# Local attention with its mix turned, its products in row halves, and the division moved to GpSimd

**Profile.** The page is one execution under the profiler, slowest core; times in us unless marked ns, Lnnn a source line. Parts: engine busy times, 40 slices in busy tenths (PEclk is TensorE's granted clock), DMA queues, the critical chain, the costliest instruction groups (busy, mean ns, idle before and its releaser), DMA issues. The chain is left out here.

```text
span 2085.4 us, 52503 instructions
## 1 busy us (share of the span) xinstructions
PE 1863.5 (89%) x20373; PEld 1362.1 (65%) x20373; DVE 1667.8 (80%) x2496; ACT 1373.8 (66%) x2231; POOL 1209.2 (58%) x996
## 2 busy tenths in 40 slices
PE   4176679999999999998999999999999999999994
PEld 2144446777776767776777776777766777677774
DVE  7986578888887888887888887888887888888874
ACT  3033457777776777776777776777776777777763
POOL 2214376666666666665566664666666666666641
PEclk7588999999999999999999999999999999999997
DMA  0002022222222222222223222223222222222220
GB/s 26 11 0 84 1 57 65 65 59 76 72 69 65 62 59 76 64 71 72 52 60 84 72 61 59 59 62 87 72 52 68 60 79 72 63 72 53 60 60 21
DMA packets 95123, 124.23 MB, mean 60 GB/s; under 512 B 27916, under 2 KB 42192, under 8 KB 94928
## 3 DMA queue, kind: packets, MB, share of 16 engines
q1 hardware_dynamic: 94928, 121.55, 23.0%
HBM read 20.03 MB, written 1.05 MB: 10 GB/s over the span
## 5 line engine op out<-in xcount | busy, mean ns | idle before, releaser
L1427 POOL TENSOR_TENSOR local_roped<-local_roped,local_turned 128x1024 f32<-128x1024 f32 x192 | 454.1, 2365 | 166.0 <-DVE local_roped L1484 150.9
L1420 POOL TENSOR_TENSOR local_turned<-local_normed,local_tables 128x512 f32<-128x512 f32 x384 | 500.4, 1324 | 0.1
L1418 POOL TENSOR_TENSOR local_hold_p<-all_zero 128x1 f32<-128x1 f32 x192 | 117.5, 612 | 470.0 <-DVE local_normed L1478 464.4
L1107 PE MATMUL psum<-front_wqkv,local_xs_t 128*128 128x512 f32 x768 | 370.3, 605 | 1.5 <-DVE local_probs L1526 0.8
L1472 DVE TENSOR_REDUCE local_sums<-local_squares 128x16 f32<-128x1024 f32 x192 | 233.3, 1215 | 167.3 <-ACT local_squares L1313 167.3
L1351 ACT COPY front_k_t<-psum 64x1024 f32<-64x1024 f32 x192 | 193.1, 1006 | 102.7 <-PE psum L1120 101.6
L1484 DVE TENSOR_TENSOR local_roped<-local_normed,local_tables 128x1024 f32<-128x1024 f32 x192 | 238.5, 1242 | 12.4 <-DVE local_normed L1478 4.2
L1116 PE MATMUL psum<-front_wqkv,local_xs_t 128*128 128x512 f32 x384 | 201.0, 605 | 52.3 <-DVE local_hid_t L1489 42.8
L1478 DVE TENSOR_TENSOR local_normed<-psum,local_rnorm 128x1024 f32<-128x1024 f32 x192 | 231.0, 1203 | 9.5 <-ACT local_rnorm L1320 9.5
L1388 ACT COPY local_q_t<-psum 128x1024 f32<-128x1024 f32 x96 | 97.2, 1013 | 208.9 <-PE psum L1120 208.9
L1313 ACT ACTIVATE local_squares<-psum 128x1024 f32<-128x1024 f32 x192 | 196.4, 1023 | 56.7 <-PE psum L1107 54.4
(11 more groups left out here) (207 smaller groups left out, 3224.4 us busy)
## 6 DMA issues: line engine op xcount, KB each, us to landing
front_v_span<-local_v_rows SPq DMA_DIRECT2D x576, 128.0 KB, 2.4
front_v_span<-local_v_rows SPq DMA_DIRECT2D x380, 64.0 KB, 2.0
front_wqkv<-in_L_ffn_Wqkv SPq DMA_DIRECT2D x18, 512.0 KB, 3.6
front_wo<-in_L_ffn_Wo SPq DMA_DIRECT2D x6, 512.0 KB, 4.8
front_w<-in_L_ffn_W SPq DMA_DIRECT2D x6, 341.0 KB
rwkv_xin<-in_L_attn_x SPq DMA_DIRECT2D x2, 512.0 KB, 4.1
all_rotary<-in_rotary SPq DMA_DIRECT2D x1, 1024.0 KB, 6.3
out<-final_y SPq DMA_DIRECT2D x2, 512.0 KB, 3.2
```

The costliest lines, as they stand in the source:

```text
L1107: mm = pe.matmul(dst[:, c:c + 512], xs_t[:, t.s, 0:P], wqkv[:, part * INNER + c:part * INNER + c + 512], start=True, stop=True)
L1420: pool.tensor_tensor(heads(turned[:])[:, :, half:half + HALF], heads(normed[:, which, t.s, :])[:, :, HALF - half:HEAD_DIM - half], tab[:, ...
L1427: pool.tensor_tensor(roped[:, which, t.s, :], roped[:, which, t.s, :], turned[:], ALU.add).then_inc(roped_done, 1)
```

**Starting point.**

| what | before |
|---|---|
| time, median of 3 runs (lowest to highest) | 2085.36 us (2080.61 to 2086.12) |
| profiled execution, its time and span | 2087.21 us, 2085.4 us |
| mean granted TensorE clock | 0.961 |
| busy over the span: TensorE products | 1863.5 us (89%) |
| TensorE weight loads (beside the products) | 1362.1 us (65%) |
| VectorE | 1667.8 us (80%) |
| ScalarE | 1373.8 us (66%) |
| GpSimd | 1209.2 us (58%) |

**Task.**

```
q = l2norm(x @ Wq) * q_scale;  k = l2norm(x @ Wk) * k_scale;  v = x @ Wv      # inner size 1024
q = rotary(q) * scale;  k = rotary(k) / scale
# a window of 32 queries sees its own 32 keys and the 32 before it
sim  = einsum('bhwie,bhwje->bhwij', q, k2) * 8;  sim = where(mask, -max, sim)
attn = softmax(sim, -1)                                                      # rows of 64
out  = einsum('bhwij,bhwje->bhwie', attn, v2)                                # the mix
x    = out @ Wo + x                                                          # then the feed-forward
```

**Patch.** The turned mix: the values are the stationary operand and the turned probabilities stream past them, so the mixed tile comes out of PSUM already turned; the step's turning of the mixed rows is gone, and ScalarE copies the mixed tile from PSUM to o_t. The output weights are loaded in a matching order, by four transfers in place of one. Row halves: the products q·k and the mix use 64 of the 128 rows, one head at a time, with 64 columns streaming for q·k and 32 for the mix; the keys need no zeros, and one copy of 128 partitions writes them in place of two of 64. `claim` is a product of one column ahead of each of the two groups. The division: VectorE sums and inverts in the step before, and GpSimd, first in its step, multiplies the probabilities (128 x 1024) by the inverse sums before they are turned; VectorE's multiplication of the mixed rows is gone. Several stages stand in another order on each engine, and q_t, probs_t and o_t have two buffers.

```diff
-        self.k_t = st.sbuf("k_t", [P, 2, PAIRS, 2, WINDOW + P])
-        self.v_span = st.sbuf("v_span", [P, 2, WINDOWS, 2, PAIRS * HEAD_DIM])
+        self.k_t = st.sbuf("k_t", [P, 2, PAIRS, WINDOW + P])
+        self.v_span = st.sbuf("v_span", [P, 2, WINDOWS, PAIRS * HEAD_DIM])
...
     def load_output(self, sp, l):
-        sp.dma_start(self.wo[:], self.dram[3][l].rearrange("(c p) n -> p c n", p=P)).then_inc(self.wo_loaded, 16)
+
+        rows = self.dram[3][l].rearrange("(m b a d) n -> a b d m n", b=2, a=2, d=HEAD_DIM)
+        for a in range(2):
+            for b in range(2):
+                sp.dma_start(self.wo[b * HEAD_DIM:(b + 1) * HEAD_DIM, 4 * a:4 * a + 4, :], rows[a, b]).then_inc(self.wo_loaded, 16)
...
-        q_t = st.sbuf("q_t", [P, PAIRS, P])
+        q_t = st.sbuf("q_t", [P, 2, PAIRS, P])
...
-        probs_t = st.sbuf("probs_t", [P, PAIRS, P])
-        mixed = st.sbuf("mixed", [P, INNER])
-        o_t = st.sbuf("o_t", [P, PAIRS, P])
+        probs_t = st.sbuf("probs_t", [P, 2, PAIRS, P])
+        zero_b = st.sbuf("zero_b", [P, 1], BF16)
+        o_t = st.sbuf("o_t", [P, 2, PAIRS, P])
...
+        halved = lambda t: t.rearrange("p (e c d) -> p e c d", e=2, d=HEAD_DIM)
+        by_parity = lambda t: t.rearrange("p (c e d) -> p e c d", e=2, d=HEAD_DIM)
...
+                halves = slice(0, P // 2), slice(P // 2, P)
+
+                def head(t, c, e):
+
+                    return t[:, e * 512 + c * HEAD_DIM:e * 512 + (c + 1) * HEAD_DIM]
...
                     for c in pairs:
                         for w in range(WINDOWS):
                             rows = slice(w * WINDOW, (w + 1) * WINDOW)
-                            mm = pe.matmul(sim_ps[rows, c * 2 * SPAN:(c + 1) * 2 * SPAN], q_t[:, c, rows],
-                                           k_t[:, t.s, c, :, w * WINDOW:w * WINDOW + SPAN],
-                                           start=False, stop=(c == PAIRS - 1), skip_group_check=True)
+                            for e, half in enumerate(halves):
+                                mm = pe.matmul(head(sim_ps, c, e)[rows], q_t[half, t.s, c, rows],
+                                               k_t[half, t.s, c, w * WINDOW:w * WINDOW + SPAN],
+                                               start=False, stop=(c == PAIRS - 1), skip_group_check=True)
                     mm.then_inc(sim_psum, 1)
...
-                def mix(t, pairs):
-
-                    for c in pairs:
-                        for w in range(WINDOWS):
-                            rows = slice(w * WINDOW, (w + 1) * WINDOW)
-                            mm = pe.matmul(kv_ps[rows, c * P:(c + 1) * P], probs_t[:, c, rows],
-                                           v_span[:, t.s, w, :, c * HEAD_DIM:(c + 1) * HEAD_DIM], start=True, stop=True)
+                def claim(dst, column, start):
+
+                    pe.matmul(dst[:, 0:1], consts.ident_b[:], column, start=start, stop=start, skip_group_check=True)
+
+                def mix(t, groups):
+
+                    for w in range(WINDOWS):
+                        rows = slice(w * WINDOW, (w + 1) * WINDOW)
+                        for m in groups:
+                            for a in (0, 1):
+                                for b in (0, 1):
+                                    c, at = 2 * m + b, (4 * a + m) * P + w * WINDOW
+                                    mm = pe.matmul(kv_ps[halves[b], at:at + WINDOW], v_span[halves[a], t.s, w, c * HEAD_DIM:(c + 1) * HEAD_DIM],
+                                                   probs_t[halves[a], t.s, c, rows], start=True, stop=True)
                     mm.then_inc(mix_psum, 1)
-
-                def turn_mixed():
-                    for c in range(PAIRS):
-                        mm = pe.transpose(turn_ps[:, c * P:(c + 1) * P], mixed[:, c * P:(c + 1) * P], consts.ident[:])
-                    mm.then_inc(ot_psum, 1)
 
                 def project_out(t):
                     if t.at % NT == 0:
-                        pe.wait_ge(wo_loaded, 16 * t.l + 16)
+                        pe.wait_ge(wo_loaded, 64 * t.l + 64)
                     for c in range(PAIRS):
-                        mm = pe.matmul(small_ps[:, 0:DIM], o_t[:, c, :], wo[:, c, :], start=(c == 0), stop=(c == PAIRS - 1))
+                        mm = pe.matmul(small_ps[:, 0:DIM], o_t[:, t.s, c, :], wo[:, c, :], start=(c == 0), stop=(c == PAIRS - 1))
...
                     if pair(m6):
                         if p1:
                             pe.wait_ge(qt_ready, p1.N + 1)
-                        elif t:
-                            pe.wait_ge(pt_ready, t.N)
-                        elif m2:
-                            pe.wait_ge(ot_ready, m2.N + 1)
+                        elif m1:
+                            pe.wait_ge(pt_ready, m1.N + 1)
                         up((0, 1), up_psum)
+                    if p2:
+                        if m1:
+                            pe.wait_ge(ot_ready, m1.N + 1)
+                        elif p1:
+                            pe.wait_ge(k_normed, p1.N + 1)
+                        project(p2, 1, kv_ps, wk_loaded, k_psum)
+                    if m2:
+                        if pair(m4):
+                            pe.wait_ge(xn_done, 4 * m4.M + 4)
+                        elif p2:
+                            pe.wait_ge(xst_ready, p2.N + 1)
+                        elif pair(m5):
+                            pe.wait_ge(ffn_added, TILES + m5.M)
+                        pe.wait_ge(ot_ready, m2.N + 1)
+                        project_out(m2)
                     if p1:
                         if pair(m6):
                             pe.wait_ge(hid_done, 3 * m6.M + 1)
...
                         values(p1, 0)
-                    if m2:
-                        if pair(m4):
-                            pe.wait_ge(xn_done, 4 * m4.M + 4)
-                        elif pair(m5):
-                            pe.wait_ge(ffn_added, TILES + m5.M)
-                        pe.wait_ge(ot_ready, m2.N + 1)
-                        project_out(m2)
-                    if p1:
                         pe.wait_ge(qt_ready, p1.N + 1)
                         pe.wait_ge(k_roped, p1.N + 2)
                         if pair(m6):
                             pe.wait_ge(hid_done, 3 * m6.M + 3)
                         turn_qk(p1, K, kt_psum)
-                    if p2:
-                        if m1:
-                            pe.wait_ge(mixed_done, m1.N + 1)
-                        elif p1:
-                            pe.wait_ge(k_normed, p1.N + 1)
-                        project(p2, 1, kv_ps, wk_loaded, k_psum)
...
                         values(p1, 1)
-                    if m1:
-                        pe.wait_ge(mixed_done, m1.N + 1)
+                        if p2:
+                            pe.wait_ge(q_normed, p2.N + 1)
+                        elif t:
+                            pe.wait_ge(sim_sub, t.N + 1)
+                        onto_mask(p1)
+                    if t:
                         if p1:
                             pe.wait_ge(kt_ready, p1.N + 1)
                         elif pair(m6):
                             pe.wait_ge(hid_done, 3 * m6.M + 3)
-                        else:
-                            pe.wait_ge(pt_ready, m1.N + 1)
-                        turn_mixed()
-                    if p1:
-                        if p2:
-                            pe.wait_ge(q_normed, p2.N + 1)
-                        else:
-                            pe.wait_ge(sim_sub, t.N + 1)
-                        onto_mask(p1)
+                        pe.wait_ge(probs_normed, t.N + 1)
+                        turn_probs(t)
                     if pair(m4):
...
-                            pe.wait_ge(wo_added, m2.N + 2)
-                        pe.transpose(small_ps[:, 0:P], xs[:, p3.s, :], consts.ident[:]).then_inc(xst_psum, 1)
-                    if p1:
-                        pe.wait_ge(kt_ready, p1.N + 1)
-                        similarities(p1, lower)
-                    if t:
-                        if m1:
-                            pe.wait_ge(ot_ready, m1.N + 1)
-                        pe.wait_ge(exp_done, t.N + 1)
-                        turn_probs(t)
-                    if pair(m3):
-                        pe.wait_ge(wo_added, m3.N + 2)
-                        if p3:
-                            pe.wait_ge(xst_ready, p3.N + 1)
-                        elif m2:
-                            pe.wait_ge(wo_added, m2.N + 2)
-                        else:
-                            pe.wait_ge(ffn_added, TILES + m3.M - 1)
-                        dst = small_ps[:, 0:DIM]
-                        pe.matmul(dst, consts.shift[:, 0, :], xb[:, :, m3.j + 1, DIM // 2:DIM], start=True, stop=False)
-                        pe.matmul(dst, consts.shift[:, 1, :], xb[:, :, m3.j, DIM // 2:DIM], start=False, stop=True).then_inc(shift_psum, 1)
                     if pair(m6):
                         pe.wait_ge(hid_done, 3 * m6.M + 3)
```

(192 more changed lines are left out.)

6 lines of the change are left out of this document (removed).

**Effect.** New time over old: 1.0288, so slower.

| what | before | changed |
|---|---|---|
| time, median (lowest to highest) | 2084.3 us (2080.61 to 2086.12) | 2145.25 us (2137.35 to 2147.62) |
| mean granted TensorE clock of the profiled execution | 0.961 | 0.920 |
| busy: TensorE products | 1863.5 us | 1848.1 us |
| VectorE, ScalarE, GpSimd | 1667.8, 1373.8, 1209.2 us | 1633.2, 1254.2, 1422.6 us |
| instructions of all engines in the trace | 52503 | 75642 |

The changed kernel is slower: ratio 1.0288, 95% interval 1.0257 to 1.0319. Both medians are of four runs.

The account below looks back on a forecast made before the run. TensorE was taken to bound the local stage. Per step, 1.0 + 0.6 - 0.3 = 1.3 us, less 0.2 for waits, leaves 1.1 us; over 96 steps that gives 105 us, so 1980 us, range 1890 to 2090.

Parts of the forecast that it names:

- TensorE sets the pace: Local stage: TensorE is busy 577.5 of 600 us, other engines have slack, so changes on TensorE should move the time.
- The terms of the sum: TensorE, per step: 1.0 us saved plus 0.6 saved less 0.3 added, 1.3 us; 0.2 returns, leaving 1.1 us.
- the turning that goes: TensorE, local stage: the turning of the mixed rows disappears, saving 33.2 / 32 = 1.0 us a step.
- cheaper pairs of a weight load and a product: Similarities and mix on TensorE: 128 pairs at 34 ns become 256 at 15 ns, 4.4 to 3.8 us, saving 0.6.
- two claims: TensorE: the one-column products ahead of the similarities and the mix add about 0.3 us a step, an estimate.
- 0.2 for waits: Local stage: 0.2 us of the 1.3 us saved per step was allowed to come back as waiting.
- GpSimd's multiplication fits in its wait: GpSimd's added 2.4 us pass falls into its 5.0 us wait; busy some 14.2 of 17.6 us a step, not binding.
- the price of a pair: Similarities and mix on TensorE: pairs are held by streaming, not starting, so smaller ones take an estimated 15 ns each.
- The way to the other side: TensorE: 256 small pairs start too slowly, 23 ns each, 5.9 us a step, about 2160 us; chance of slower 0.19.

**Why the prediction was wrong.**

It forecast 1980 us and faster, and the kernel took 2145 us against 2084.

**TensorE sets the pace: right.** In the steps repeated from TensorE's hardware loop it is busy for 67.69 of 68 us after the change.

**The terms of the sum: near where nothing else interferes, but the gain there is in part another one.** The sum was 1.0 us a step for the turning that goes, 0.6 for cheaper pairs of a weight load and a product, less 0.3 for two claims and 0.2 for waits, 1.1 us in all. In the repeated steps, from the start of one group to the start of the next, the turning of the mixed rows took 0.87 us, and it went. The 256 small pairs were put at 15 ns each, 3.8 us; measured were 1.65 us for the 128 of the similarities, 13 ns each, and 2.0 us for the 128 of the mix, 16 ns each, together 3.65 us. By the same measure the 128 large pairs before took 4.0 us, 31 ns each, and not the 4.4 us of the groups' busy times, in which neighbouring groups overlap. So the pairs saved 0.35 us and not 0.6. The two claims take 0.2 us. These three terms give 1.0 us. The measured gain in these steps is 1.48 us, 18.44 to 16.96, and most of the rest, 0.4 us, is idle time of TensorE: it fell from 0.53 to 0.15 us a step, since its wait of 1.05 us for VectorE's feed-forward rows in every second step went. The wait before the change, from 900 to 1500 us (in total, times, longest):

```profile
PE psum L1116 <- DVE local_hid_t L1489: 13.9, 14, 1.1
```

The prediction had let 0.2 us come back as waits; that the gain in the loop beat its 1.1 us is luck. On 1.48 us in all 96 steps the kernel would take 2084 - 96 x 1.48 = 1942 us. The Trainium skill, "TensorEngine Tiling (Array Packing)", section "Instruction Overhead", speaks of about 60 cycles of overhead for each matmul, 25 ns at 2.4 GHz. By an estimate from that figure the 256 pairs would take 6.4 us; the trace's 3.65 us does not agree, for products in different parts of the array.

**GpSimd's multiplication fits in its wait: right.** The pass takes 1.9 us, and GpSimd's wait for the normalised rows fell from 161.6 us to 92.2 us of the same 600; it stays busy for 440 of 600. The multiplication had been put at 2.4 us. GpSimd's passes over the sines got longer, from 1324 to 1516 ns, and it was not the limit.

**The step that failed: the price of a pair was taken as the time of its products, and the program's own length was not counted.** 256 pairs in place of 128, less eight turns, make TensorE's program about 655 loads and products a step instead of about 415. Only four of the sixteen steps of a layer run again from instructions already there. In the other twelve they are fetched, and TensorE stops for instructions that are not there yet. This is the main cause of the slower time, and four things show it:

- The idle stretches stand in the middle of a group, mostly of the mix, with no semaphore between. Over the local stage, 95 us lie between two instructions of one group, against 0 before. They recur after 125, 251 or 376 products with their weight loads, so at multiples of about 251 instructions, and end a median 2.6 us (80% of them between 2.3 and 3.0) after the start of the last instruction packet. A packet is 16 KB.
- With TensorE's loop written out and everything else the same, the clean steps got the same stretches, and went from 16.96 to 18.96 us; the kernel took 2181 us. The same edit to the kernel before brought seven packets into 74 us where there were none, and left it at 2082 us.
- With the similarities put back to half as many, larger products, 128 instructions a step fewer, the kernel took 2093 us, 53 us less, though TensorE's products got longer and a wait of 1.0 us a step for a second key copy was added.
- With half of the mix left out, the kernel took 1965 us in its one run; the steps inside the loop gained 0.3 us and the fetched ones 2.5 us.

The Trainium skill, "Runtime: NRT & Kernel Launch", section "Instruction fetch mechanics", says that an engine's instruction memory is a queue refilled in blocks of 16 KiB, 256 instructions, 128 KiB of it for TensorE, and that crossing a block costs little since it is mostly hidden. The size of the block agrees with the 16 KB packets and with stretches at multiples of about 251 instructions here. That it is hidden holds for about 415 instructions in 18.8 us, and not for about 655 in 17.

**Where the fetch falls behind is in a burst, by what the traces give; no run shows this alone.** 655 instructions in 17 us would be one block of about 251 every 6.5 us. But the similarities and the mix now stand next to each other, some 512 instructions in 3.65 us, so a block is used up in 1.8 us, and a stop ends only 2.6 us after its packet began. At the 31 ns of a large pair a block lasted 3.9 us. The idle time inside groups follows the bursts: 95 us in the changed kernel, 42 us with half of the mix (384 instructions in 2.7 us), 11 us with the old similarities (384 in 4.0 us), none before (256 in 4.0 us, in four parts). Why a packet does not start earlier stays open.

**What follows the stretches costs about as much.** The granted clock stood at its lower level, 1.2 GHz, for 191 us of the local stage (its last pieces left out) after the change and 17 us before. Each of its 44 falls in the local stage came in an idle stretch of TensorE of 0.8 to 2.5 us or within 2 us after one, though not every such stretch was followed by one; in the repeated steps of the loop, where no stop was over 0.84 us, there was no fall. 174 us more at half speed cost up to 87 us. The sum from both: 1942 us as in the loop, plus 133 us of idle stretches over 0.3 us between products in the local stage, plus 87 us, is 2162 us, against 2145 measured. It counts some idle time twice, as the kernel before has 70 us of such stretches itself, and not all of that went into the 1942. The two parts were not separated by a run of their own, so how the loss divides between them is worked out and not shown.

**The way to the other side that the prediction named** was that small pairs start too slowly, 23 ns each. The time came near its 2160 us by chance, as the reason was another: when the instructions are there, a pair takes 13 to 16 ns.

What stays open: whether the row halves would pay with a shorter program. Rolling the mix itself into a small hardware loop was not tried.

**What to carry to other kernels.**

Before splitting products into smaller ones, count instructions per microsecond of each engine, in its densest stretch as well as over a step, and look at whether the code there is repeated by a hardware loop or run once; here 415 in 18.8 us streamed without loss, and 655 in 17 us, 512 of them in 3.65 us, did not. An idle stretch labelled "issue" in the middle of a group, at regular counts of instructions, is a wait for instructions. Where a kernel has both repeated and straight parts, compare the same step in both: the repeated ones tell what the engines can do, the difference what the fetch takes.

**What the runs showed of the hardware.**

- The instruction queue's 16 KB packets appear only where TensorE's code is not repeated: none from 432 to 500 us in the loop, nine in 68 us outside it. A stop inside a group ended a median 2.6 us after the last packet began.
- The granted clock fell to 0.50 after stops of only 0.8 to 2.5 us, 44 times, in pieces of 3.4 us and sometimes 6.8. The kernel before stops as well, for about 1.05 us in every second step, where it waits for VectorE, and its clock fell only five times in the local stage, each time after a stop of 1.9 to 2.4 us.
- Products of 64 rows with 32 or 64 columns, spread over the array, go at 13 to 16 ns a pair of load and product, against 31 ns for 128 rows and 128 columns by the same measure, start to start.
